# Gathers for a mixture of experts: two sets of row buffers for an expert's first two tiles, and the last tile's list of destinations selected on VectorE

### Which function is being tuned?

```python
H, I, E, K = 512, 256, 32, 4
logits = jnp.einsum('th,eh->te', x, gate_w)
topk_w, topk_ids = jax.lax.top_k(softmax(logits), K)
topk_w = topk_w / jnp.sum(topk_w, axis=-1, keepdims=True)
order = jnp.argsort(topk_ids.reshape(-1))
tok = order // K
buf = jnp.zeros((E, C, H)).at[sorted_eid, pos].set(x[tok], mode='drop')   # C = 2 * N // E = 512
gu = jnp.einsum('ech,ehf->ecf', buf, w13)
g, u = jnp.split(gu, 2, axis=-1)
eo = jnp.einsum('eci,eih->ech', silu(g) * u, w2)
routed = jnp.zeros_like(x).at[tok].add(eo[sorted_eid, pos] * flat_w[order][:, None])
shared = silu(x @ shared_gate_w) * (x @ shared_up_w) @ shared_down_w
out = residual + routed + shared
```

### Which lines change?

The first two tiles of even experts get two buffers of their own (`xrows_odd`, buffers 4 and 5), those of odd experts keep buffers 0 and 1; third and fourth tiles keep buffers 2 and 3. Both gathers for expert e + 3 are issued behind expert e's last addition, then the third and fourth tile of expert e + 2. TensorE's loop over the experts takes two at a time, so that the buffers' numbers are constants. Which list of destinations an expert's last tile uses (that of its second, third or fourth tile) was chosen by branches on GpSimd; now VectorE selects it for all experts at once, by seven operations after the lists are made and two that compare the counts, and GpSimd makes one addition without a branch.

```diff
@@ -247,6 +247,10 @@
         slot_w = probsT[:, 1, 1, 0, 0:P]
         rows_from = probsT[:, 1, 1, 1, 0:P].bitcast(I32)
         rows_to = probsT[:, 1, 1, 1, P:2 * P].bitcast(I32)
+        rows_to_last = probsT[:, 1, 1, 0, P:P + E].bitcast(I32)
+        third_tile, fourth_tile = onehot[:, 0, 0, :], onehot[:, 0, 1, :]
+        tiles_of_rows = onehot[:, 1, :, :].rearrange("p k e -> p (k e)").rearrange("p (e c) -> p e c", c=CH)
+        to_third, to_fourth = onehot[:, 0, 2, :], onehot[:, 0, 3, :]
         scat_to = sb("scat_to", [P, NT, TOPK], I32)
 
 
...
@@ -344,6 +350,14 @@
             for b in range(NB):
                 body(b, b % 2, stages[b])
 
+        def rows_buf(col):
+
+            return xrows[:, col, :] if col < CH else xrows_odd[:, col - CH, :]
+
+        def base_col(even, c):
+
+            return CH + c if even else c
+
         def steps_of(eng, e):
 
             before = eng.value_load(meta[0:1, e, 0:1], min_val=SF * CH - 1, max_val=(SF + E) * CH)
...
@@ -637,38 +651,39 @@
 
             def gather(e, c):
                 col = e * CH + c
+                buf = base_col(e % 2 == 0, c) if c < 2 else c
                 pool.indirect_dma_start(
-                    out=xrows[:, c, :], out_offset=None, in_=xn_d,
-                    in_offset=bass.IndirectOffsetOnAxis(ap=rows_from[:, col:col + 1], axis=0)).then_inc(rows_in[c], 16)
-
-            def add_rows(e, c, buf):
-                col = e * CH + c
+                    out=rows_buf(buf), out_offset=None, in_=xn_d,
+                    in_offset=bass.IndirectOffsetOnAxis(ap=rows_from[:, col:col + 1], axis=0)).then_inc(rows_in[buf], 16)
+
+            def add_rows(to, buf):
                 pool.indirect_dma_start(
-                    out=sum_d, out_offset=bass.IndirectOffsetOnAxis(ap=rows_to[:, col:col + 1], axis=0),
+                    out=sum_d, out_offset=bass.IndirectOffsetOnAxis(ap=to, axis=0),
                     in_=orow[:, buf, :], in_offset=None, compute_op=ALU.add).then_inc(orow_stored[buf], 16)
 
-            def by_tiles(more_steps, two, three, four):
+            def add_tile(e, c, buf):
+                add_rows(rows_to[:, e * CH + c:e * CH + c + 1], buf)
+
+            def by_tiles(more_steps, third, third_and_fourth):
                 with pool.If(more_steps > 1):
                     with pool.If(more_steps > 2):
-                        four()
+                        third_and_fourth()
                     with pool.Else():
-                        three()
+                        third()
                 with pool.Else():
-                    two()
-
-            def nothing():
-                pass
-
-            def extra_gathers(e, more_steps):
+                    pass
+
+            def extra_gathers(e, rows_used):
 
                 def third():
+                    pool_wait(xt_done, rows_used)
                     gather(e, 2)
 
                 def third_and_fourth():
-                    gather(e, 2)
+                    third()
                     gather(e, 3)
 
-                by_tiles(more_steps, nothing, third, third_and_fourth)
+                by_tiles(more[e], third, third_and_fourth)
 
             def steps_after_first(e):
                 return pool.value_load(meta[0:1, e, 1:2], min_val=1, max_val=CH - 1)
...
@@ -677,14 +692,14 @@
 
                 def first_middle():
                     pool_wait(orow_ready, before + 3)
-                    add_rows(e, 1, MID1)
+                    add_tile(e, 1, MID1)
 
                 def both_middles():
                     first_middle()
                     pool_wait(orow_ready, before + 4)
-                    add_rows(e, 2, MID2)
-
-                by_tiles(more[e], nothing, first_middle, both_middles)
+                    add_tile(e, 2, MID2)
+
+                by_tiles(more[e], first_middle, both_middles)
 
             def middles_landed(e):
 
...
@@ -695,35 +710,42 @@
                     first_middle()
                     pool_wait(orow_stored[MID2], 16 * (extra_before(pool, e, 3) + 1))
 
-                by_tiles(more[e], nothing, first_middle, both_middles)
+                by_tiles(more[e], first_middle, both_middles)
+
+            def gathers_ahead(e, before):
+
+                if e + 3 < E:
+                    pool_wait(xt_done, before + 3)
+                    for c in range(2):
+                        gather(e + 3, c)
+                if e + 2 < E:
+                    extra_gathers(e + 2, before + 2 + more[e + 1])
+                if e + 3 < E:
+                    more[e + 3] = steps_after_first(e + 3)
 
             more = {}
             for c in range(2):
-                pool_wait(xt_done, (SF - 1) * CH + c + 1)
                 gather(0, c)
-            more[0], more[1] = steps_after_first(0), steps_after_first(1)
-            pool_wait(xt_done, SF * CH)
-            extra_gathers(0, more[0])
+            for e in range(3):
+                more[e] = steps_after_first(e)
+            pool_wait(xt_done, (SF - 1) * CH + 2)
+            for c in range(2):
+                gather(1, c)
+            extra_gathers(0, SF * CH)
             before = SF * CH - 1
+            pool_wait(xt_done, before + 3)
             for c in range(2):
-                pool_wait(xt_done, SF * CH + c + 1)
-                gather(1, c)
+                gather(2, c)
+            extra_gathers(1, before + 2 + more[0])
+            pool_wait(last_rows_ready, 1)
             for e in range(E):
                 pool_wait(orow_ready, before + 2)
-                add_rows(e, 0, FIRST)
+                add_tile(e, 0, FIRST)
                 middle_rows(e, before)
                 before = pool.snap(before + more[e] + 1, min_val=SF * CH - 1, max_val=(SF + E) * CH)
-                if e < E - 1:
-                    pool_wait(xt_done, before + 2)
-                    if e < E - 2:
-                        gather(e + 2, 0)
-                    extra_gathers(e + 1, more[e + 1])
                 pool_wait(orow_ready, before + 1)
-                by_tiles(more[e], lambda: add_rows(e, 1, LAST), lambda: add_rows(e, 2, LAST), lambda: add_rows(e, 3, LAST))
-                if e < E - 2:
-                    pool_wait(xt_done, before + 3)
-                    gather(e + 2, 1)
-                    more[e + 2] = steps_after_first(e + 2)
+                add_rows(rows_to_last[:, e:e + 1], LAST)
+                gathers_ahead(e, before)
                 middles_landed(e)
                 pool_wait(orow_stored[FIRST], 16 * (e + 1))
                 pool_wait(orow_stored[LAST], 16 * (e + 1))
...
@@ -959,7 +981,7 @@
             def step_rows(c, count, loaded=rows_in):
 
                 wait(pe, loaded[c], 16 * count)
-                transposes(psXT, xrows[:, c, :]).then_inc(xt_done, 1)
+                transposes(psXT, rows_buf(c)).then_inc(xt_done, 1)
 
             def step_down(k, w):
 
...
@@ -986,12 +1008,12 @@
                 step_down(k_before, w_before)
                 step_hidden(k)
 
-            def weights(e):
-
-                return wsplit[:, (e + 1) % 2, :], PIECES * (e + 2)
-
-            def first_product(k, e):
-                w, split = weights(e)
+            def weights(e, even):
+
+                return wsplit[:, 1 if even else 0, :], PIECES * (e + 2)
+
+            def first_product(k, e, even):
+                w, split = weights(e, even)
                 step_gate_up(k, w, split)
 
             def shared(k, nxt, w_before=None):
...
@@ -1001,12 +1023,12 @@
                     step_gate_up(k, w)
                 rest(k, k - 1, nxt, w)
 
-            def expert(e, first, last):
+            def expert(e, even, count, first=False, last=False):
 
                 before, s, more_steps = steps_of(pe, e)
-                w, split = weights(e)
-                w_before = wsplit[:, e % 2, :]
-                rest(s, before, (1, e + 1), w_before)
+                w, split = weights(e, even)
+                w_before = wsplit[:, 0 if even else 1, :]
+                rest(s, before, (base_col(even, 1), count), w_before)
                 step_gate_up(s + 1, w)
                 if not first:
                     pe.wait_ge(last_ready, e)
...
@@ -1021,8 +1043,9 @@
                 with pe.Else():
                     pass
                 k = s + more_steps
-                rest(k, before + more_steps, (0, SF + 1, rows_shared) if last else (0, e + 2), w, split)
-                first_product(k + 1, e + 1)
+                nxt = (0, SF + 1, rows_shared) if last else (base_col(not even, 0), count if even else count + 1)
+                rest(k, before + more_steps, nxt, w, split)
+                first_product(k + 1, e + 1, not even)
 
             def over_rows(n):
 
...
@@ -1040,7 +1063,7 @@
             def rear():
 
                 before, k, _ = steps_of(pe, E)
-                w, split = weights(E)
+                w, split = weights(E, True)
                 for i in range(SR):
                     if i == 1:
                         pe.wait_ge(last_ready, E)
...
```

(37 more changed lines are left out.)

### What does the profiler show before the change?

The page is one execution under the profiler, slowest core; times in us unless marked ns, Lnnn a source line. Parts: engine busy times, 40 slices in busy tenths (PEclk is TensorE's granted clock), DMA queues, the critical chain, the costliest instruction groups (busy, mean ns, idle before and its releaser), DMA issues. The chain is left out here.

```text
span 1104.1 us, 20504 instructions
## 1 busy us (share of the span) xinstructions
PE 957.2 (87%) x5314; PEld 725.9 (66%) x5315; DVE 661.7 (60%) x1484; ACT 614.9 (56%) x1519; POOL 463.4 (42%) x414
## 2 busy tenths in 40 slices
PE   4897999989898987689898778988889887998998
PEld 3775766667666755467676566766667666776775
DVE  2576888888887866558445444454444544454546
ACT  2476776867677656333356454554555554465631
POOL 3623425545545450260343333543435433444444
PEclk9998999999999998689899888998999988999999
DMA  7440100000000001345377655766777765767565
GB/s 260 146 184 1 58 11 11 21 1 21 1 20 1 21 1 59 99 81 127 104 179 197 184 176 159 188 188 157 188 201 161 197 174 157 196 162 197 112 195 201
DMA packets 67382, 132.39 MB, mean 120 GB/s; under 512 B 7672, under 2 KB 9720, under 8 KB 67312
## 3 DMA queue, kind: packets, MB, share of 16 engines
q1 hardware_dynamic: 45696, 86.34, 23.3%
q0 software_dynamic: 21616, 45.24, 20.5%
HBM read 95.38 MB, written 36.18 MB: 119 GB/s over the span
## 5 line engine op out<-in xcount | busy, mean ns | idle before, releaser
L956 PE MATMUL psS<-wsplit,xT_hi 128*128 (+1 forms) x808 | 269.5, 415 | 4.0 <-DVE xT_lo L1659 2.6
L646 POOL DMA_INDIRECT sum_rows<-orow,probsT x85 | 136.2, 1603 | 277.3 <-ACT orow L1266 191.6
L956 PEld LDWEIGHTS psS<-wsplit,xT_hi 128*128 128x128 f32 x808 | 150.9, 196 | 44.2 <-issue 13.1
L1654 DVE TENSOR_TENSOR wsplit<-wbuf,wsplit (+1 forms) x204 | 131.9, 687 | 59.4 <-ACT wsplit L1246 59.3
L956 PE MATMUL psS<-wsplit,xT_lo 128*128 (+1 forms) x404 | 161.6, 400 | 0.0
L971 PE MATMUL psS<-wsplit,hidT_hi 128*128 (+1 forms) x404 | 145.1, 442 | 1.7 <-DVE hidT_lo L1708 1.7
L1188 ACT ACTIVATE probs<-psS,nmax 128x256 f32<-128x256 f32 x256 | 117.8, 480 | 28.0 <-DVE nmax L1551 28.0
L743 PE MATMUL psS<-ident,xrows 128*128 128x128 f32 x404 | 66.7, 290 | 63.6 <-DMA xrows<-xn_scratch,probsT 60.0
L1659 DVE TENSOR_TENSOR xT_lo<-psS,xT_hi 128x512 fp32r<-128x512 f32 x101 | 69.6, 689 | 85.7 <-ACT xT_hi L1251 85.5
L1246 ACT ACTIVATE wsplit<-wbuf (+1 forms) x204 | 117.9, 627 | 0.8
L640 POOL DMA_INDIRECT xrows<-xn_scratch,probsT x85 | 91.4, 1075 | 48.2 <-issue 21.6
(11 more groups left out here) (207 smaller groups left out, 1804.9 us busy)
## 6 DMA issues: line engine op xcount, KB each, us to landing
wbuf<-in_L_ffn_w SPq DMA_DIRECT2D x32, 1024.0 KB, 6.6
wbuf<-in_L_ffn_w SPq DMA_DIRECT2D x32, 512.0 KB, 8.5
sum_rows<-xn SPq DMA_DIRECT2D x10, 512.0 KB, 6.1
x_all<-in_x SPq DMA_DIRECT2D x8, 512.0 KB, 3.4
xn_scratch<-xn SPq DMA_DIRECT2D x16, 256.0 KB, 2.0
xrows<-xn_scratch SPq DMA_DIRECT2D x16, 256.0 KB, 4.0
wbuf<-sum_rows SPq DMA_DIRECT2D x8, 512.0 KB, 8.3
out_rows<-x_all SPq DMA_DIRECT2D x16, 256.0 KB, 2.3
```

What stands on the lines that cost most here:

```text
L646: pool.indirect_dma_start(out=sum_d, out_offset=bass.IndirectOffsetOnAxis(ap=rows_to[:, col:col + 1], axis=0), in_=orow[:, buf, :], in_off ...
L956: mm = pe.matmul(psG1, xT, w[:, cols], start=start, stop=stop)
L1654: dve.tensor_tensor(lo, raw, hi, ALU.subtract).then_inc(w_split, 1)
```

### How long did it take before?

| what | value |
|---|---|
| time, median of 3 runs | 1103.14 us (1098.7 to 1106.55) |
| the profiled execution | 1106.49 us, its span 1104.1 us |
| PE, DVE, ACT, POOL busy | 87%, 60%, 56%, 42% of the span |
| granted clock of TensorE, whole span | 0.944 |
| 515 to 600 us: PE busy, clock, DMA share | 76.04 of 85 us, 0.96, 0.58 |
| 600 to 700 us | 81.22 of 100 us, 0.86, 0.66 |
| 700 to 800 us | 87.71 of 100 us, 0.95, 0.69 |
| 800 to 900 us | 86.99 of 100 us, 0.96, 0.71 |
| 900 to 1000 us | 90.03 of 100 us, 0.94, 0.68 |
| 1000 to 1104 us | 93.70 of 104 us, 1.00, 0.62 |

### What did the forecast say?

The prediction took TensorE, starved by late gathers in the expert stage, to bound the kernel. From 1103 us it took 64 of gather waits and 21 of stretched steps, giving 1018 us, range 996 to 1058.

### What happened to the run time?

New time over old: 0.9396, so faster.

The changed kernel took 1034.95 us (median of 4 runs, 1033.01 to 1037.62) against 1100.92 us before (1098.14 to 1106.55): a ratio of 0.9396, 95% interval 0.9349 to 0.9444. The profiled execution of the changed kernel has a span of 1035.9 us, 68.2 less than before.

The account below looks back on a forecast made before the run.

Parts of the forecast that it names:

- Nearly all of 69 us of gather waits should go: Expert stage: of TensorE's 73.3 us idle for gathered rows, all but the first gather's wait, some 69 us, nearly all goes.
- the sum: Whole kernel: 1103 us less 64 and less 21 gives the forecast time of 1018 us.
- The sum's term of 64 us: Expert stage: the part of some 69 us of TensorE's waits for gathered rows that was taken off 1103 us.
- Issued about two experts, over 20 us, before use: GpSimd's gathers: both of an expert leave over 20 us before use, against a landing of 8.4 us at worst.
- The ceiling of 113 us: Expert stage: the most to be gained, as 85 steps taking 527.2 us would need 414 at 4.87 each.
- the forecast's 4.87 us each: TensorE in the expert stage: length of a fed step, from three steps that took 14.6 us.
- Half of the stretched time comes back, 21 us: TensorE's steps: about half of the stretched time is gained, since a shorter stage loads the DMA engines more.
- 44 us of stretch: Expert stage: about 44 us of the ceiling is steps stretched, it was thought, by the granted clock.
- The way to a slower kernel: GpSimd's waits for an expert's last addition to land become the limit: 1114 us; slower by over 1% had chance 0.04.
- 16.8 us for each of 32 experts: Expert stage if the chain of addition landings were the limit: 538 us for the stage.
- The selected list is worth little: GpSimd and VectorE: the list replaces branches, its vector operations fall into the wait before the first expert; little gain.

### Why the forecast of a gain held, and where it was 17 us off

The changed kernel took 1034.95 us against 1100.92 before, a ratio of 0.9396 (0.9349 to 0.9444). The forecast was 1018 us, with a range of 996 to 1058. It took 85 us off 1103: 64 of waits for gathered rows and 21 of shorter matmuls. Between the profiled executions 68.2 us went: 45.8 of idle time of TensorE and 22.4 of busy time.

**The main cause.** Indirect gathers reached TensorE too late, since GpSimd issued them too shortly before their use; the change issues them earlier. TensorE's matmuls idled 60.0 us for gathered rows before and 4.2 us after, its weight loads 73.3 and 4.7. With the second set of buffers kept, but an expert's first two tiles gathered two experts ahead at their old places, the kernel took 1069.7 us, and weight loads waited 47.6 us in front of first tiles again. With only the gathers of third and fourth tiles put back it took 1055.1 us, and 23.3 us of waits came back in front of third tiles. So the first two tiles' lead is worth 34.7 us and the third and fourth tiles' 20.2 us; how the rest of the 66 us divides stays open.

**"Nearly all of 69 us of gather waits should go": they went, but were worth less than the sum had.** The 69 us were read from the weight loads, which overlap with matmuls. The page of the kernel before has both:

```profile
L743 PE MATMUL psS<-ident,xrows 128*128 128x128 f32 x404 | 66.7, 290 | 63.6 <-DMA xrows<-xn_scratch,probsT 60.0
L743 PEld LDWEIGHTS psS<-ident,xrows 128*128 128x128 f32 x404 | 48.3, 146 | 92.3 <-DMA xrows<-xn_scratch,probsT 73.3
```

Of the weight loads' waits 68.6 us went, but the matmuls idled only 55.8 us less for gathered rows. The sum's term of 64 us was 8.2 too large by that.

**"Issued about two experts, over 20 us, before use": wrong in size.** Measured from a gather's start to its rows' transposition, the median lead of first tiles is 14.4 us and the least 9.7, since an expert of two tiles is two steps of about 5 us. It was enough all the same: the slowest landing was 7.9 us.

**The ceiling of 113 us: too high.** The stage's end was read one tile too late: from 528.52 to 1050.82 us the 85 steps took 522.3 us; at the forecast's 4.87 us each they need 414, so 108 us. And 4.87 us is among the shortest steps, not the mean of fed ones. With two sets of buffers for the first and the last result of an expert (1015.08 us), TensorE was busy 99% between 600 and 900 us at a granted clock of 1.00, and the 85 steps took 431.1 us, 5.07 each. That leaves 91 us.

**Half of the stretched time comes back, 21 us: the size held by luck.** With the waits gone TensorE's matmuls took 934.8 us instead of 957.2, 22.4 less, as the granted clock between 600 and 700 us rose from 0.86 to 0.98. The forecast had 44 us of stretch, by the 4.87 us a step, and let the DMA engines' higher load keep half of it. The DMA share did rise, from 0.69 to 0.86 between 700 and 800 us, but it was not the limit: with the two sets of result buffers the DMA share was 0.87 there and the granted clock 1.00. Even then the matmuls took 930.8 us, 26.4 less than before; most of the other half was never there to come back.

**The failed step is a wait that the sum had no term for.** With TensorE fed, results come sooner and additions take longer to land (6.3 us in the median, 4.9 before). ScalarE, which showed no wait for one before, now waits 22.8 us in 9 places until the one buffer of an expert's first or last result is free. VectorE works on what ScalarE writes, and TensorE's matmuls idled 18.2 us for VectorE's tiles, 13.7 more than before. With the 8.2 us above that makes 21.9; some 3.7 us of other idle time went, so 45.8 us of idle time went where the forecast had 64. One such place, in ScalarE's, GpSimd's and TensorE's timelines of the changed kernel:

```profile
604.86 0.69 ACT L1291 ACTIVATE orow<-psS,probsT 128x512 f32<-128x512 f32 x1 [2.64 <-DMA sum_rows<-orow,probsT]
```

```profile
590.78 1.43 POOL L655 DMA_INDIRECT xrows<-xn_scratch,probsT  x1 [0.30 <-issue]
592.51 1.23 POOL L655 DMA_INDIRECT xrows<-xn_scratch,probsT  x1 [0.30 <-issue]
595.63 1.63 POOL L660 DMA_INDIRECT sum_rows<-orow,probsT  x1 [1.88 <-issue]
```

```profile
609.59 0.44 PE L765 MATMUL psS<-ident,hid 128*128 128x128 f32 x2 [1.60 <-DVE hid L1714]
```

GpSimd issues the addition of an expert's first result at 595.63, behind two gathers and 1.88 us of idling for which the profile names no cause. ScalarE can write the next expert's first result only at 604.86, 9.2 us later, and everything behind that in its program is late, so that TensorE idles 1.60 us at 609.59 for the hidden rows. A second set of result buffers took this wait away and gained 19.9 us (1034.95 to 1015.08). Of the 19.4 us between the two profiled executions, 15.4 are idle time of TensorE and 4.0 busy time; the waits for VectorE's tiles fell from 18.2 to 3.5 us. That this time lies near the forecast's 1018 is in part chance, as the forecast's term for the gathers was too large.

**The way to a slower kernel was named in the right place, but it acted elsewhere.** It had the landing of additions become the limit through GpSimd's own waits. Those fell, from 40.0 to 26.2 us. The later landings were felt through the result buffers on ScalarE instead. Its price, 16.8 us for each of 32 experts, was worked out from no row; the stage took 16.3 us an expert before and 14.0 after.

**The selected list is worth little: right.** With branches on GpSimd again and VectorE's operations left out the kernel took 1033.16 us, not to be told from 1034.95. VectorE makes the list between 529.18 and 530.68 us; after one more operation it idles 3.93 us anyway until the first gathered rows have been transposed.

### What carries over to other kernels?

When a consumer waits for an indirect gather, measure the lead, from its issue to its use, against its time to landing, tile by tile: a second buffer pays only by the lead that it allows, and one with the old lead took no wait off first tiles here (47.6 us of waits against 46.9 without it). Price such a wait by the idle time of the matmuls (60.0 us here) and not of the weight loads (73.3). In a program in order, a DMA that depends on nothing near by should not stand behind one that waits for a landing. Before counting on the whole gain, ask which buffers behind the fed engine were free only because it was starved: here it was the buffers of an expert's first and last result, and a second set of them was worth another 19.9 us.

### What was not expected of the hardware?

In the kernel before and in the changed one a gather of 128 rows of 2 KB took 3.3 us to land at least, yet 4.6 to 5.2 in the median and 8.4 at most beside the weights' DMAs, and an indirect addition of the same size up to 9.9 us. Yet at a DMA share of 0.87 and 220 GB/s, with a second set of buffers for the first and the last results, these latencies cost TensorE next to nothing (99% busy): additions still took 6.6 us in the median, but each had a buffer and each gather a lead to hide behind.
